# One-hot loads per iteration in the sum passes and the hops, and a new split of the hops' scaling

## The diff under test

In the sum passes and the hops the one-hots are loaded one batch at a time (224 KB, each with its own semaphore), released by the sum of that batch, 12 batches ahead. In the hops ScalarE scales six of the seven tiles, VectorE scales the seventh of the next batch between its two subtractions, the indices are copied for four gathers at once, eight to eleven ahead, and each gather waits for TensorE's sum of ten batches before in addition to its index.

```diff
@@ -1803,22 +1803,21 @@
         index = sb("index", [P, 12, 1], i32)
         sums = ctx.enter_context(nc.psum_tensor(f"{name}_sums_ps", [P, 56, F], fp32))
         degrees = ctx.enter_context(nc.psum_tensor(f"{name}_degrees_ps", [P, 512], fp32))[:, 0:NB].unsqueeze(2)
-        came, rows_came = [sem(f"came{s}") for s in range(3)], [sem(f"rows_came{n}") for n in range(12)]
+        came, rows_came = [sem(f"came{n}") for n in range(12)], [sem(f"rows_came{n}") for n in range(12)]
         indexed, halved, parted, summed, added, order, gate = (sem(n) for n in ("indexed", "halved", "parted", "summed", "added", "order", "gate"))
         table_rows = m.cols_all.rearrange("p n w -> (p n) w")
         with nc.Block() as block:
             @block.sync
             def _(sp):
-                def load(quad, s):
-                    sp.dma_start(onehot[:, s, :, :, :].rearrange("p i t n -> p (i t n)").bitcast(fp32).rearrange("p (b w) -> p b w", b=4),
-                                 m.hot_d[:, bass.ds(quad * 4, 4), :]).then_inc(came[s], 16)
+                def load(it, s, i):
+                    sp.dma_start(as_words(onehot[:, s, i, :, :]), m.hot_d[:, bass.ds(it, 1), :]).then_inc(came[s * 4 + i], 16)
 
                 def step(it, s, i, k, more, _):
-                    if i == 3 and look_ahead(it, 12):
+                    if look_ahead(it, 12):
                         sp.wait_ge(summed, it + 5)
-                        load(k * 3 + s + 3, s)
-                for s in range(3):
-                    load(s, s)
+                        load(it + 12, s, i)
+                for n in range(12):
+                    load(n, n // 4, n % 4)
                 each12(sp, step)
 
             @block.scalar
@@ -1874,8 +1873,7 @@
                     add_zeros(nc, m, degrees, True)
 
                 def step(it, s, i, k, more, _):
-                    if i == 0:
-                        pe.wait_ge(came[s], k * 16 + 16)
+                    pe.wait_ge(came[s * 4 + i], k * 16 + 16)
                     pe.wait_ge(parted, it + 1)
                     blocks = table.of(it, i)
                     pe.sem_inc(gate, 1)
@@ -2073,72 +2071,83 @@
             return ctx.enter_context(nc.sbuf_tensor(f"{name}_{n}", s, d))
         onehot = sb("onehot", [P, 3, 4, BATCH, P], bf16)
         x = sb("x", [P, 12, BATCH, F])
-        index = sb("index", [P, 12, 1], i32)
+        index = sb("index", [P, 12], i32)
         parts = sb("parts", [P, 4, 3, BATCH * F])
         sums = ctx.enter_context(nc.psum_tensor(f"{name}_sums_ps", [P, 56, F], fp32))
-        came, arrived = [sem(f"came{s}") for s in range(3)], [sem(f"arrived{n}") for n in range(12)]
-        indexed, weighted, halved, parted, summed, added, order, gate = (sem(n) for n in (
-            "indexed", "weighted", "halved", "parted", "summed", "added", "order", "gate"))
+        came, arrived = [sem(f"came{n}") for n in range(12)], [sem(f"arrived{n}") for n in range(12)]
+        indexed, weighted, seventh, halved, parted, summed, gate = (sem(n) for n in (
+            "indexed", "weighted", "seventh", "halved", "parted", "summed", "gate"))
         table = m.cols_all.rearrange("p n w -> (p n) w")
         with nc.Block() as block:
             @block.sync
             def _(sp):
-                def load(quad, s):
-                    sp.dma_start(onehot[:, s, :, :, :].rearrange("p i t n -> p (i t n)").bitcast(fp32).rearrange("p (b w) -> p b w", b=4),
-                                 m.hot_s[:, bass.ds(quad * 4, 4), :]).then_inc(came[s], 16)
+                def load(it, s, i):
+                    sp.dma_start(as_words(onehot[:, s, i, :, :]), m.hot_s[:, bass.ds(it, 1), :]).then_inc(came[s * 4 + i], 16)
 
                 def step(it, s, i, k, more, _):
-                    if i == 3 and look_ahead(it, 12):
+                    if look_ahead(it, 12):
                         sp.wait_ge(summed, it + 5)
-                        load(k * 3 + s + 3, s)
-                for s in range(3):
-                    load(s, s)
+                        load(it + 12, s, i)
+                for n in range(12):
+                    load(n, n // 4, n % 4)
                 each12(sp, step)
 
             @block.gpsimd
             def _(pool):
                 def step(it, s, i, k, more, _):
-                    pool.wait_ge(indexed, it + 1)
+                    n = s * 4 + i
+                    if i == 0:
+                        pool.wait_ge(indexed, k * 3 + s + 1)
+                    if not isinstance(it, int) or it > 11:
+                        pool.wait_ge(summed, it - 5)
                     pool.sem_inc(gate, 1)
-                    nc.gpsimd.indirect_dma_start(x[:, s * 4 + i, :, :].rearrange("p c f -> p (c f)"), None, table,
-                                                 bass.IndirectOffsetOnAxis(index[:, s * 4 + i, :], 0)).then_inc(arrived[s * 4 + i], 16)
-                each12(pool, step)
+                    nc.gpsimd.indirect_dma_start(x[:, n, :, :].rearrange("p c f -> p (c f)"), None, table,
+                                                 bass.IndirectOffsetOnAxis(index[:, n:n + 1], 0)).then_inc(arrived[n], 16)
+                each12(pool, step, first=12)
 
             @block.scalar
             def _(act):
-                def next_index(it, n):
-                    nc.scalar.copy(index[:, n, :], m.map[:, bass.ds(it, 1)]).then_inc(indexed, 1)
+                def next_indices(it, s):
+                    nc.scalar.copy(index[:, s * 4:(s + 1) * 4], m.map[:, bass.ds(it, 4)]).then_inc(indexed, 1)
 
                 def step(it, s, i, k, more, _):
                     act.wait_ge(arrived[s * 4 + i], k * 16 + 16)
                     act.wait_ge(summed, it + 1)
                     act.sem_inc(gate, 1)
-                    if look_ahead(it, 8):
-                        next_index(it + 8, (s * 4 + i + 8) % 12)
-                    for t in range(BATCH):
+                    if i == 0 and look_ahead(it, 8):
+                        next_indices(it + 8, (s + 2) % 3)
+                    for t in range(BATCH - 1):
                         last = nc.scalar.activation(parts[:, i, 0, t * F:(t + 1) * F], x[:, s * 4 + i, t, :], ACT.Copy,
                                                     scale=mask[:, bass.ds(it * BATCH + t, 1)])
                     last.then_inc(weighted, 1)
                 act.sem_inc(summed, 4)
-                for n in range(8):
-                    next_index(n, n)
+                for n in range(2):
+                    next_indices(n * 4, n)
                 each12(act, step)
 
             @block.vector
             def _(dve):
-                o = Order(dve, order)
-
-                def split(it, i):
+                def scale_seventh(it, n, k):
+                    dve.wait_ge(arrived[n], k * 16 + 16)
+                    dve.wait_ge(summed, it + 1)
+                    dve.sem_inc(gate, 1)
+                    nc.vector.tensor_tensor(parts[:, n % 4, 0, (BATCH - 1) * F:], x[:, n, BATCH - 1, :],
+                                            mask[:, bass.ds(it * BATCH + BATCH - 1, 1)].to_broadcast([P, F]),
+                                            ALU.mult).then_inc(seventh, 1)
+
+                def step(it, s, i, k, more, _):
+                    whole, rest, last = (parts[:, i, q, :] for q in range(3))
                     dve.wait_ge(weighted, it + 1)
+                    dve.wait_ge(seventh, it + 1)
                     dve.sem_inc(gate, 1)
-                    whole, rest, last = (parts[:, i, q, :] for q in range(3))
                     nc.vector.tensor_tensor(rest, whole, upper(whole), ALU.subtract).then_inc(halved, 1)
+                    if more:
+                        n = s * 4 + i + 1
+                        scale_seventh(it + 1, n % 12, k + n // 12)
                     dve.wait_ge(halved, it + 1)
                     dve.sem_inc(gate, 1)
                     nc.vector.tensor_tensor(last, rest, upper(rest), ALU.subtract).then_inc(parted, 1)
-
-                def step(it, s, i, k, more, order):
-                    split(it, i)
+                scale_seventh(0, 0, 0)
                 each12(dve, step)
                 dve.wait_ge(summed, IT + 5)
                 nc.vector.tensor_copy(acc, sums[:, 0:NB, :])
```

## The computation

```python
def _L1_gnn_ref(x, edge_index, w_l, w_r, b):
    ...
    msgs = x[src]
    summed = jax.ops.segment_sum(msgs, dst, num_segments=n)
    deg = jax.ops.segment_sum(jnp.ones((msgs.shape[0],), dtype=x.dtype), dst, num_segments=n)

def _L2_gnn_ref(features, nb_W, nb_b, self_W, self_b, att1_W, att1_b, att2_W, att2_b, row, col):
    ...
    for l in range(N_LAYERS):
        ...
        vals = mask * d_inv_sqrt[row] * d_inv_sqrt[col]
        x = jax.ops.segment_sum(vals[:, None] * x[col], row, num_segments=n)
        out = out + x

def _L3_gnn_ref(h, edge_index, edge_attr, W1, b1, W2, b2, gamma, beta):
    ...
    msg = jnp.maximum(x @ W1 + b1, 0.0) @ W2 + b2
    agg = jax.ops.segment_sum(msg, dst, num_segments=n_nodes)
```

## Baseline

| | |
|---|---|
| median of the runs | 12797.23 us |
| the profiled execution's own time | 12798.09 us |
| its span in the profile | 12796.5 us |
| busy share of the span: PE, PEld, DVE, ACT, POOL | 64%, 59%, 63%, 56%, 39% |
| ACT scales of the hops, L2119 | 6048 of 334 ns |
| DVE subtractions of the hops, L2135 and L2138 | 864 of 626 ns and 864 of 630 ns |
| first scale to last scale, three hops | 7765 us to about 8285, 9523 to about 10040, the last ends near 11795 |
| DMA, 2600 to 3150 us, a stage of transfers of 112 to 224 KB and gathers | 348 GB/s, the engines over nine tenths busy |
| DMA, 5760 to 6000 us, a stage of transfers of 448 and 896 KB | 377 GB/s, the engines over nine tenths busy |

### Profiler output for the unedited kernel

The page is one execution under the profiler, slowest core; times in us unless marked ns, Lnnn a source line. Parts: engine busy times, 40 slices in busy tenths (PEclk is TensorE's granted clock), DMA queues, the critical chain, the costliest instruction groups (busy, mean ns, idle before and its releaser), DMA issues. The chain is left out here.

```text
span 12796.5 us, 435110 instructions
## 1 busy us (share of the span) xinstructions
PE 8152.8 (64%) x149095; PEld 7611.2 (59%) x149106; DVE 8094.6 (63%) x16922; ACT 7170.9 (56%) x19126; POOL 5029.8 (39%) x4482
## 2 busy tenths in 40 slices
PE   6444444588755559976766667766567666666765
PEld 6333333488644458866756656665566666565765
DVE  6777777688899999971823725607617337257047
ACT  1222222399755569966136469874489764698430
POOL 2777777444300001101704824408615148244044
PEclk8555555699988879979878686596685786865987
DMA  5555543399877769959949998789997799987897
GB/s 203 168 166 170 169 130 83 116 347 348 295 201 202 202 203 322 322 182 364 332 154 327 289 299 288 215 321 282 256 348 260 228 319 289 302 285 212 350 358 227
DMA packets 1274842, 3241.39 MB, mean 253 GB/s; under 512 B 374794, under 2 KB 771652, under 8 KB 1263522
## 3 DMA queue, kind: packets, MB, share of 16 engines
q1 hardware_dynamic: 899278, 2289.91, 50.6%
q0 software_dynamic: 331264, 823.09, 24.9%
q10 hardware_dynamic: 44116, 125.96, 3.4%
HBM read 2042.53 MB, written 1129.76 MB: 248 GB/s over the span
## 5 line engine op out<-in xcount | busy, mean ns | idle before, releaser
L1958 POOL DMA_INDIRECT mask_cols<-cols_all,mask_index x864 | 1377.2, 1594 | 1334.8 <-ACT mask_index L1967 1166.1
L521 POOL DMA_INDIRECT rows_s<-place_rec,place_index x1568 | 1638.2, 1045 | 538.1 <-issue 534.4
L2119 ACT ACTIVATE hop_parts<-hop_x,mask 128x64 f32<-128x64 f32 x6048 | 1523.3, 334 | 5.4 <-DMA hop_x<-cols_all,hop_index 5.2
L596 PE MATMUL place_slot_ps<-place_runs,place_oh_turned 50*128 50x100 f32 x3136 | 725.9, 423 | 1238.9 <-DVE place_runs L635 1220.7
L2103 POOL DMA_INDIRECT hop_x<-cols_all,hop_index x864 | 824.9, 955 | 1612.2 <-ACT hop_index L2110 1572.5
L596 PEld LDWEIGHTS place_slot_ps<-place_runs,place_oh_turned 50*128 50x128 f32 x3136 | 683.0, 328 | 1273.2 <-issue 1272.9
L2159 PE MATMUL hop_sums_ps<-hop_parts,hop_onehot 128*128 128x64 bf16 x18144 | 1115.7, 241 | 455.2 <-DVE hop_parts L2138 437.5
L2159 PEld LDWEIGHTS hop_sums_ps<-hop_parts,hop_onehot 128*128 128x128 bf16 x18144 | 984.7, 130 | 588.0 <-issue 587.0
L2135 DVE TENSOR_TENSOR hop_parts<-hop_parts 128x448 f32<-128x448 f32 x864 | 540.7, 626 | 1184.4 <-ACT hop_parts L2119 1184.4
L2049 DVE SCALAR_TENSOR_TENSOR mask_hidden<-mask_cols,att 128x448 f32<-128x448 f32 x864 | 538.5, 623 | 1093.4 <-DMA mask_cols<-cols_all,mask_index 1038.8
L1478 POOL DMA_DIRECT2D cm_onehot<-hot_d x288 | 152.1, 528 | 2029.7 <-POOLq L104 1231.0
(11 more groups left out here) (391 smaller groups left out, 25645.0 us busy)
## 6 DMA issues: line engine op xcount, KB each, us to landing
cols_all<-att_in_rows SPq DMA_DIRECT2D x216, 896.0 KB
mask_onehot<-hot_s SPq DMA_DIRECT2D x216, 896.0 KB
cols_all<-hop_in_rows SPq DMA_DIRECT2D x216, 896.0 KB
hop_onehot<-hot_s SPq DMA_DIRECT2D x216, 896.0 KB
rows_all<-blank SPq DMA_DIRECT2D x72, 1808.0 KB
ct_u<-rows_all SPq DMA_DIRECT2D x288, 452.0 KB
cm_v<-rows_all SPq DMA_DIRECT2D x288, 448.0 KB, 3.7
cm_onehot<-hot_d POOLq DMA_DIRECT2D x288, 448.0 KB
```

Source lines behind the costliest of these rows:

```text
L521: nc.gpsimd.indirect_dma_start(m.rows_s.rearrange("p n w -> (p n) w"), bass.IndirectOffsetOnAxis(index[:, j, t:t + 1], 0), rec[:, j, t, :] ...
L596: last = nc.tensor.matmul(slot_ps[b][:, t, 0:2 * NBK], oh_turned[:, b, t, :], runs[:, b, t, :], start=True, stop=True)
L1958: nc.gpsimd.indirect_dma_start(cols[:, n, :], None, table, bass.IndirectOffsetOnAxis(index[:, n, :], 0), compute_op=ALU.add).then_inc(arri ...
L2119: last = nc.scalar.activation(parts[:, i, 0, t * F:(t + 1) * F], x[:, s * 4 + i, t, :], ACT.Copy, scale=mask[:, bass.ds(it * BATCH + t, 1)])
```

## Forecast, written ahead of the run

ScalarE was taken to bound the hops; 0.25 us less an iteration over 3 x 288 iterations gives about 215 us, the sum passes 0, so 12797 - 215 = 12582 us, between 12535 and 12650 in 8 of 10 cases.

## Timing with the edit

New time over old: 0.9836, so faster.

The changed kernel takes 12583.37 us, the median of 8 runs (12578.56 to 12596.34), against 12797.07 us (12776.0 to 12801.13, 8 runs) before. The ratio is 0.9836 with a 95% interval of 0.9825 to 0.9846: 213.7 us less. The profiled execution has a span of 12576.1 us.

What follows compares the result with a forecast made beforehand.

Steps and rivals of the forecast that it cites:

- The bound: In a hop ScalarE was claimed to be the bound, busy 491.8 of 500 us over the second hop.
- the ScalarE term: In a hop, one scale and three quarters of a copy leave ScalarE: 1.77 - 0.24 - 0.06 = 1.47 us an iteration.
- 0.62 + 0.22 + 0.63 us a batch: In a hop, VectorE with the seventh tile needs 1.47 to 1.5 us an iteration, level with ScalarE.
- three resources level, 1.53 us: In a hop, ScalarE, VectorE and the DMA come out level, so an iteration takes 1.53 us, 0.25 less.
- the DMA at 1.5 us a batch: In a hop, DMA engines busy 1.43 us an iteration come to about 1.5 us with smaller transfers.
- The surcharge: Smaller transfers in a hop are a little dearer for the DMA, 348 against 377 GB/s in two stages.
- 0.25 us saved over all 288 batches of a hop: The saving of 0.25 us an iteration holds over 3 x 288 iterations of the hops, about 215 us.
- The sum passes: no change: In the sum passes, nothing leaves VectorE and smaller one-hot loads count 0, with 15 us either way.
- The rival by which loads of 224 KB would be dear: DMA needs over 1.8 us in a hop, 1.5 in a sum pass; kernel about 12870 us; slower given 0.04.

## Review

### Why the prediction was right, and where two of its steps were off

**What made the gain.** In a hop, one of the three rounds of layer 2 that gather, scale and sum the edges in 288 batches, ScalarE was the bound, and the change took work from it that did not hold up the engine that got it. Its steady pace went from 1.76 us a batch (210 batches in 370 us) to 1.456 us (220 in 320 us), and ScalarE was busy for all of both stretches. With the scale of the seventh tile moved to VectorE alone, on top of the small loads (the one-hot matrices loaded for one batch at a time, 224 KB, and not for four, 896 KB), the kernel took 12631.75 us against 12794.69 us without the move: 163 us. Copying the indices in fours, with the gathers released by the sums, brought it to 12583.37 us: 48 us more. Together that is the measured gain within the scatter of the runs.

**The bound and the ScalarE term were right.** The prediction took a batch on ScalarE from 1.77 to 1.47 us, as seven scales of 0.24 us less one, and a copy of 0.08 us of which a quarter stays. It became 1.456 us. The Trainium skill (ScalarE: Activation LUTs, section "What ACT_TABLE_LOAD costs") puts an ACTIVATE with immediate scale and bias at 186 ns + 0.833 ns an element, with about 93 ns more for each pointer operand, and has back-to-back ones overlap by about 93 ns. An estimate by that page for 64 elements and one pointer is 332 ns each, one every 239 ns; the trace agrees, with a median of 332 ns and a start every 0.24 us. By the page's figures 53 of the 332 ns, an estimate, go with the elements, so it is mostly the number of scales that counts; no run here varied their size.

**VectorE was nearer to free than forecast.** The prediction counted 0.62 + 0.22 + 0.63 us a batch, for VectorE's two subtractions and the scale that it takes over. It had seen that the second subtraction starts 0.77 us after the first. After the change it still does, with the 0.22 us scale in between, and the next batch's first subtraction follows 1.43 us after this one's. The sum of the three durations counted twice what overlaps: VectorE was busy 304.7 us in 220 batches, 1.39 us each, and idle for 15 of 320 us, so it can go slightly faster than ScalarE; how much faster no run tried.

**The first step that failed: three resources level, 1.53 us.** The prediction put the DMA at 1.5 us a batch and added 0.06 us to ScalarE's 1.47 for the meeting of three engines. Neither held a batch up. The 0.80 of a 1.78 us batch was a mean over nearly the whole hop, slow last batches included; the steady part had 0.77 of 1.76, 1.36 us, and after the change it has 0.94 of 1.456, 1.37 us. The small loads do raise the share (with them alone 0.86 in place of 0.77, at the same 260 GB/s and the same pace). That is 0.86 x 1.76 = 1.51 us a batch, as forecast, and yet the same loads later went through in 1.456 us: busy time of the DMA engines per batch was not a time below which a batch could not go. The surcharge itself came from two stages, at 348 and 377 GB/s, that differ in more than the size of their transfers. With a copy of the index put back into each batch the pace went to 1.524 us and the time up by 48 us, which other engines at their own limits would have absorbed in part.

**The second step that failed: 0.25 us saved over all 288 batches of a hop.** The saving was 0.30 us over about the first 240, some 72 us a hop, and over the rest some 5 us were lost again: from the start of the 241st batch of the first hop to that of the 288th it took 90.8 us before and 96.3 after. There most or all of each gather's 128 lanes carry no edge (by how the index table is built; no run counts them), and all such filling lanes read one and the same row of DRAM. The transfers set the pace, with a DMA share of 0.97 before and 0.95 after but only 211 and 201 GB/s. With the filling lanes given rows of their own, and nothing else changed in the hops, those batches took 68.2 us, 1.45 us each as all others, and the kernel took 12476.56 us. Why the stretch became 5 us slower and did not stay as it was is shown in part: with the one-hots of four batches in one load again it took 92.5 us, so the small loads account for about two thirds of it over the three hops, and the rest is open. The two errors cancelled: 0.25 x 288 = 72 us a hop was forecast, and 521.2 - 452.9 = 68 us came, so 12582 us was forecast and 12583 us measured. That is luck. The number was better than the reasoning behind it.

**The sum passes: no change, as forecast.** The small loads alone gave a ratio of 1.0002 (0.9992 to 1.0012). The rival by which loads of 224 KB would be dear and the kernel end slower, at about 12870 us, did not come about. The Trainium skill (DMA: Bandwidth & Descriptors, section "Rules for kernel authors") asks for at least 1 MiB a DMA for maximum bandwidth. Neither 224 KB nor 896 KB reaches that, and no run here tries 1 MiB. The two sizes gave the same time at 260 GB/s, and also at the faster pace: with loads of 896 KB again the changed kernel took 12580.0 us. The trace agrees in direction alone: the busy share is higher with the small loads, and they cost some 3 us a hop in the last batches, where the transfers set the pace.

**What stays open.** How the 48 us divide between the fewer copies and the gathers' new release was not tried. The pace fell by more than three quarters of a copy, 0.07 against 0.06 us a batch; in the kernel with an index in each batch the scales themselves took 348 ns in the mean against 333, and no run says why. A longer mean alone need not cost anything: in the third hop of the kernel with the small loads alone it was 350 ns against 333 before, at the same pace of 1.764 us a batch.

### What to carry to other kernels

When one engine is busy for the whole of a loop, find a gap that another engine has inside its own dependence chain, and place a small operation of the next iteration there: here 0.22 us went into such a gap, and the operation behind it started no later. Read the pace of a loop in windows, not as a mean over the pass; a mean hides a stretch with another bound, and a saving multiplied by all iterations then counts those that cannot take it. Filling entries of an index table should name different rows.

### What the runs showed of the hardware that was not expected

Gathers of which most or all lanes read the same row of DRAM are slow. In the last batches of a hop the core's DMA moved 201 GB/s at a share of 0.95, and 315 GB/s at 0.94 when the filling lanes read rows of their own; nothing else was changed in those stages.

A higher DMA busy share is not a higher load: one-hots in loads of 224 KB in place of 896 KB took it from 0.77 to 0.86 at the same 260 GB/s and the same time, and at a share of 0.94 ScalarE was still busy all the time and set the pace.

TensorE's granted clock was 0.50 throughout the steady part of the first hop before, which is 1.2 GHz, when it was busy 273 of 370 us and paused in most batches for the second subtraction (219 of 288 in that hop). At the faster pace it was 0.79, a mix of 1.2 and 2.4 GHz, and 0.59 in the last batches, where it was busy for half of the time. TensorE was not what the hop waited for in the steady part, so the gain there does not come from that.
